# Grouped convolutions as packs of sixteen 32x32 fp32 products, with the stages around them reordered

### What does this kernel compute?

```python
def _L1_cond_ref(x, c, weight, c_weight, bias):      # _L3_cond_ref is the same
    out = lax.conv_general_dilated(x, weight, window_strides=(1,), padding=[(4, 4)],
                                   dimension_numbers=('NCH', 'OIH', 'NCH'), feature_group_count=4)
    ctx = jnp.einsum('nd,od->no', c, c_weight)
    return out + ctx[:, :, None] + bias[None, :, None]

x = x + L0_ffn(mix0(x))     # x W^T + bias + 16 low-rank updates
x = x + L1_ffn(conv1(x))    # top-2 gates over 4 low-rank experts
x = x + L2_ffn(mix2(x))     # x W^T + bias + one adapter per batch
x = x + L3_ffn(conv3(x))    # gelu(h W_in + b) W_out + b, 512 -> 2048 -> 512
```

### What was edited?

A convolution is done in plain fp32 for half of the batches at once. The residual is stored in groups of eight channels, so that after the turn each group (four features x eight channels) fills 32 partitions. Four groups (row tiles) and four pairs of batches (column tiles) give sixteen 32x32 products for a shift, and three shifts make a pack of 48. The windows and the bands are no longer split. The context is computed by 32 small products in the new layout. Splits, sums and copies are put in another order on ScalarE, GpSimd and VectorE; the loads of the pieces keep their order and their waits.

```diff
+GR = P // G      # 32
+GP = G // 2
+BP = HB // G     # 2
-        win = hi_lo("windows", [P, B, P + 2])
-        band = hi_lo("band", [P, 2, SHIFTS, P])
-        res = sb("residual", [P, B, S, C])
+        win = sb("windows", [P, B, P + 2])
+        res = sb("residual", [P, B * G, S, CG])
+        bands = sb("bands", [P, 2, SHIFTS, GR])
...
-            def do_conv(layer, q, terms=(0, 1, 2)):
-                for n in terms:
-                    i, j = TERMS[n]
-                    pe.wait_ge(win_lo if j == "lo" else win_hi, T * layer + q + 1)
-                    for d in range(SHIFTS):
-                        last = product(conv_ps(q), band[i][:, layer, d, :], win[j][:, quad(q), d:d + P],
-                                       n == 0 and d == 0, n == 2 and d == SHIFTS - 1)
+            def do_conv(layer, h):
+                pe.wait_ge(win_kept, T * layer + HT * (h + 1))
+                for d in range(SHIFTS):
+                    for g in range(G):
+                        rows = slice(GR * g, GR * (g + 1))
+                        for pair in range(G):
+                            b = h * HB + BP * pair
+                            last = product(psum[GR * pair:GR * (pair + 1), conv_bank(h, g), 0:BP * P]
+                                           .rearrange("p (b m) -> p b m", b=BP),
+                                           bands[rows, layer, d, :], win[rows, b:b + BP, d:d + P],
+                                           d == 0, d == SHIFTS - 1)
+                last.then_inc(convolved, 1)
...
+            def do_context():
+                for layer in range(2):
+                    cw = first[:, FIRST[("cw1", "cw3")[layer]]].rearrange("p (g f) -> p g f", g=G)
+                    for g in range(G):
+                        for pair in range(G):
+                            last = product(psum[GR * pair:GR * (pair + 1), 0, 0:2 * HALVES * G * BP]
+                                           .rearrange("p (n h g b) -> p n h g b", n=2, h=HALVES, g=G)[:, layer, :, g, :],
+                                           cw[:, g, :],
+                                           condT.rearrange("p (h q b) -> p h q b", h=HALVES, q=G)[:, :, pair, :])
...
TensorE, block 3:
             do_conv(1, 0)
             do_turn(1, x3_done)
+            do_back(1, 0)
+            do_back(1, 1)
             do_conv(1, 1)
-            do_back(1, 0)
-            do_conv(1, 2)
-            do_back(1, 1)
-            do_conv(1, 3)
-            do_back(1, 2)
...
             do_up(0, 0, HB)
+            do_back(1, 2)
             do_back(1, 3)
+            pe.wait_ge(conv3_lo, GP)
             do_up(1, 0, HB)
ScalarE:
-            keep_conv(1)
-            piece_high(down_piece(0), range(0, 2))
...
             keep_feat(0)
-            piece_high(down_piece(0), range(2, 3))
             exp_gates(0)
-            piece_high(down_piece(0), range(3, S))
...
+            for u in range(T):
+                conv3_high(u)
+            piece_high(down_piece(0))
             piece_high(up_piece(1))
             piece_high(down_piece(1))
             later_pieces = {FG: up_piece(2), FG + 2: down_piece(2), 2 * FG: up_piece(3), 2 * FG + 2: down_piece(3)}
             for f in range(FK):
...
GpSimd:
-            pool.wait_ge(x2_lo, 2 * HALVES)
-            for n in range(down_piece(0), PIECES):
+            pool.wait_ge(gated_done, HALVES)
+            pool.wait_ge(agg2_ready, 1)
+            mixing_matrix(nc.gpsimd, 2)
+            link(nc_sum(w_sum[:], raw[:, W2, 0], raw[:, W2, 1], ALU.add))
+            link(nc_sum(w_sum[:], w_sum[:], raw[:, W2, 2], ALU.add))
+            nc_sum(w_sum[:], w_sum[:], raw[:, W2, 3], ALU.add).then_inc(w2_summed, 1)
+            small_low(B2S, *small_b2)
+            for n in range(up_piece(0), PIECES):
                 piece_low(n)
```

More of the change, by code:

```diff
@@ L85 @@
 FIRST, FIRST_W = columns(
[L86 to L90, removed]
+    ("condT", B), ("W0_0", P), ("W0_2", P), ("b0_0", 1), ("b0_2", 1), ("coef", ER), ("scal", ER), ("W1_0", P),
+    ("W1_2", P), ("b1_0", 1), ("b1_2", 1), ("W2_0", MK), ("W2_2", MK), ("b2", 2 * MK), ("in_tile", T), ("place", P),
+    ("cw1", P), ("cw3", P), ("fside", G))
+FIRST_PARTS = {"first": slice(0, FIRST["W2_0"].start), "second": slice(FIRST["W2_0"].start, FIRST["cw1"].start),
+               "third": slice(FIRST["cw1"].start, FIRST_W)}
 MIXP, MIXP_W = columns(("mask", NB), ("bk0", MK), ("bk2", MK), ("wk0", C * MK), ("ident", P), ("adapter", 1), ("of_tile", T),
@@ L200, in program @@
         diag = {part: t[:, 1] for part, t in hid.items()}
-        bias_rows = hid["hi"][0:2 * T, 0]
-        loaded = {n: sem(f"{n}_loaded") for n in ("first", "third", "mix_a", "mix_b", "merge0", "merge1", "xr",
+        bias_rows = hid["hi"][:, 0]
+        loaded = {n: sem(f"{n}_loaded") for n in ("first", "second", "third", "mix_a", "mix_b", "merge0", "merge1", "xr",
                                                   "x0", "x1", "later", "lora", "bands", "ids")}
@@ L247, in program @@
         condT = first[:, FIRST["condT"]]
-        small_bands = bands[:], {k: v[:].rearrange("p n d f -> p (n d f)") for k, v in band.items()}
-        small_loras = lora[:], {k: v[:] for k, v in low2.items()}
+        small_b1 = lora[:, 0:D], {k: v[:, 0:D] for k, v in low2.items()}
+        small_b2 = lora[:, D:LORA_W], {k: v[:, D:LORA_W] for k, v in low2.items()}
         small_a2 = (later[:, LATER["A2"]].rearrange("p (s f) -> p s f", s=S), {k: v[:, :, D:] for k, v in w2.items()})
-        BANDS, A2S, LORAS = 1, 2, 3
+        A2S, B1S, B2S = 1, 2, 3
         def bank_pair(h):
@@ L261, in win_ps, with conv_bank, conv_ps, conv_base @@
             return psum[:, (q + 2) % T, :].rearrange("p (b m) -> p b m", b=NB)
-        def conv_ps(q):
-            return psum[:, 4 + q, :].rearrange("p (b m) -> p b m", b=NB)
+        def conv_bank(h, g):
+            return ((0, 1, 4, 5), (4, 5, 6, 7))[h][g]
+        def conv_ps(h, gp):
+            first_bank = conv_bank(h, 2 * gp)
+            return psum[:, first_bank:first_bank + 2, 0:BP * P].rearrange("p g (b m) -> p g b m", b=BP)
+        def conv_base(gp):
+            return conv_pre[:, gp].rearrange("p (g b) m -> p g b m", g=2)
         def feat_ps(h):
             return psum[:, 2, 0:HT * NF1].rearrange("p (t f) -> p t f", t=HT)
-        def back_ps(q):
-            return psum[:, (q + 2) % T, :].rearrange("p (b j o) -> p b j o", b=NB, j=S)
-        turned_bias = psum[0:2 * T, 3, P:2 * P]
+        def back_ps(u):
+            return psum[:, (u + 2) % T, :].rearrange("p (s b c) -> p s b c", s=S, c=2 * CG)
+        def back_part(u, g, b):
+            return psum[:, (u + 2) % T, :].rearrange("p (s q b g o) -> p q s b g o", s=S, q=G, b=BP, g=2)[:, :, :, b, g, :]
+        def tokens_of(v, u):
+            h, gp = divmod(u, GP)
+            return v.rearrange("p (s h b c) -> p h s b c", s=S, h=HALVES, c=C)[:, h, :, :, 2 * CG * gp:2 * CG * (gp + 1)]
+        turned_bias = psum[:, 3, P:2 * P]
         def sums_ps(s):
-            return psum[:, 2, ROWS // 2 + s * SUM_W:ROWS // 2 + (s + 1) * SUM_W]
+            return psum[:, 5, s * SUM_W:(s + 1) * SUM_W]
         def gatedT_ps(h):
@@ L375, in _ @@
                 load_x(h)
-            load("bands", bands[:])
+            load("bands", bands[:].rearrange("p n d f -> p (n d f)"))
             load_first("third")
@@ L403, in _ @@
             nc.gpsimd.memset(ones, 1.0).then_inc(filled, 1)
-            for part in ("hi", "lo"):
-                for end in (0, P + 1):
-                    nc.gpsimd.memset(win[part][:, :, end:end + 1].bitcast(F32), 0.0).then_inc(filled, 1)
+            for end in (0, P + 1):
+                nc.gpsimd.memset(win[:, :, end:end + 1], 0.0).then_inc(filled, 1)
             nc.gpsimd.memset(midS[:].bitcast(F32), 0.0).then_inc(filled, 1)
+            nc.gpsimd.memset(aggb_four[:], 0.0).then_inc(filled, 1)
             nc_sum = nc.gpsimd.tensor_tensor
@@ L555, in do_z0 @@
                 pe.wait_ge(x_lo if j == "lo" else x_hi, k + 1)
-                for s in range(S):
+                for s in chunks:
                     if k == 0 and n == 0 and s % 2 == 0:
@@ L567, in do_turn @@
                 pe.wait_ge(ready, S * (h + 1))
+                if h:
+                    pe.wait_ge(conv_based, GP if ready is x1_done else T + GP)
                 for b in range(h * HB, (h + 1) * HB):
-                    last = nc.tensor.transpose(win_ps(b // NB)[:, b % NB, :], res[:, b].rearrange("p s c -> p (s c)"),
+                    last = nc.tensor.transpose(win_ps(b // NB)[:, b % NB, :], res[:, b * G:(b + 1) * G].rearrange("p g s c -> p (g s c)"),
                                                ident)
@@ new lines, in do_back @@
+            def do_back(layer, u):
+                pe.wait_ge(conv_based, T * layer + u + 1)
+                for g in range(2):
+                    for b in range(BP):
+                        last = nc.tensor.transpose(back_part(u, g, b), conv_base(u % GP)[:, g, b], ident)
```

(158 more changed lines are left out.)

113 lines of the change are left out of this document (49 added, 64 removed).

### What does the profiler show before the change?

How to read it: one execution, slowest core, us unless ns; L and a number is a source line. 1 busy time by engine, 2 the same in 40 slices (tenths; PEclk the granted TensorE clock), 3 DMA queues, 4 the chain that set the end, 5 groups by cost and what they waited for, 6 DMA issues and landing times.

```text
span 176.3 us, 2419 instructions; the slowest of 8 cores (173.8 to 176.3 us)
## 1 busy us (share of the span) xinstructions
PE 170.9 (97%) x955; PEld 145.1 (82%) x955; DVE 71.7 (41%) x149; ACT 69.7 (40%) x130; POOL 66.4 (38%) x61
## 2 busy tenths in 40 slices
PE   7799999999999999999999999999999999999992
PEld 7546999977899989988997888888888888888881
DVE  1249846985565649776408101111011110111132
ACT  3512645437453622322496216263252732022200
POOL 2030499999350290000099507428073380000000
PEclk9969999999999999999999999999999999999998
DMA  5999987042330006000004350150600000000014
GB/s 171 236 256 347 318 295 263 6 126 115 110 128 4 0 0 238 4 0 0 0 6 123 130 223 0 33 208 0 238 0 0 0 4 0 0 0 0 0 59 178
DMA packets 4106, 16.83 MB, mean 95 GB/s; under 512 B 512, under 2 KB 1280, under 8 KB 2816
## 3 DMA queue, kind: packets, MB, share of 16 engines
q1 hardware_dynamic: 3744, 16.30, 27.7%
q10 hardware_dynamic: 352, 0.40, 0.6%
HBM read 15.64 MB, written 1.05 MB: 95 GB/s over the span
## 4 chain that ended last, share of the span: by engine, by line
PE 94%; DMA 3%; DVE 1%; issue 0%; SPq 0%; DVEq 0%
PE psum L463 89%; DMA merge_pack<-in_merge 3%; PE psum L588 2%; PE psum L569 2%; DVE rows L1221 0%; DVE merge_pack L982 0%; PE psum L639 0%; SPq L348 0%; PE psum L513 0%; DVEq L981 0%
## 5 line engine op out<-in xcount | busy, mean ns | idle before, releaser
L421 POOL TENSOR_TENSOR piece_lo<-piece_raw,piece_hi 128x512 fp32r<-128x512 f32 x36 | 47.6, 1350 | 57.3 <-ACT piece_hi L860 47.4
L1216 DVE TENSOR_TENSOR hidden_lo<-scratch,hidden_hi 128x512 fp32r<-128x512 f32 x16 | 12.8, 802 | 65.9 <-ACT hidden_hi L954 65.9
L949 ACT ACTIVATE scratch<-psum,later_pack 128x512 f32<-128x512 f32 x16 | 11.0, 689 | 45.1 <-PE psum L463 45.1
L463 PE MATMUL psum<-hidden_hi,piece_hi 128*128 128x512 f32 x64 | 25.0, 391 | 0.0
L463 PE MATMUL psum<-hidden_lo,piece_hi 128*128 128x512 f32 x64 | 24.9, 389 | 0.0
L463 PE MATMUL psum<-hidden_hi,piece_lo 128*128 128x512 f32 x64 | 24.9, 389 | 0.0
L463 PE MATMUL psum<-turned_hi,piece_hi 128*128 128x512 f32 (+1 forms) x104 | 23.1, 344 | 0.0
L463 PE MATMUL psum<-turned_lo,piece_hi 128*128 128x512 f32 (+1 forms) x104 | 22.7, 340 | 0.0
L463 PE MATMUL psum<-turned_hi,piece_lo 128*128 128x512 f32 (+1 forms) x104 | 22.7, 340 | 0.0
L860 ACT CAST piece_hi<-piece_raw 128x512 fp32r<-128x512 f32 x36 | 20.0, 619 | 3.4 <-DMA piece_raw<-in_pieces 3.4
L463 PEld LDWEIGHTS psum<-turned_lo,piece_hi 128*128 128x128 f32 x104 | 17.1, 189 | 2.2
(11 more groups left out here) (154 smaller groups left out, 237.2 us busy)
## 6 DMA issues: line engine op xcount, KB each, us to landing
piece_raw<-in_pieces SPq DMA_DIRECT2D x9, 1024.0 KB, 5.7
merge_pack<-in_merge SPq DMA_DIRECT2D x2, 512.0 KB, 6.3
rows<-in_xr SPq DMA_DIRECT2D x1, 1024.0 KB, 11.0
piece_raw<-in_w SPq DMA_DIRECT2D x2, 512.0 KB, 12.6
residual<-in_x SPq DMA_DIRECT2D x2, 512.0 KB, 14.4
lora_pack<-in_lora SPq DMA_DIRECT2D x1, 512.0 KB, 18.7
out<-rows SPq DMA_DIRECT2D x2, 256.0 KB, 2.1
bands<-in_bands SPq DMA_DIRECT2D x1, 384.0 KB, 15.6
```

What stands on the lines that cost most here:

```text
L421: last = nc.gpsimd.tensor_tensor(part["lo"], raw[:, n % RAW_SLOTS, q], part["hi"].bitcast(F32), ALU.subtract)
L463: return nc.tensor.matmul(dst, lhsT, rhs, start=start, stop=stop)
L949: nc.scalar.activation(hidden[:, f % 2], up_ps(f), ACT.Gelu_apprx_tanh, bias=later[:, LATER["interb"]][:, f:f + 1]).then_inc(gelu, 1)
L1216: nc.vector.tensor_tensor(hid["lo"][:, slot], hidden[:, f % 2], hid["hi"][:, slot].bitcast(F32), ALU.subtract).then_inc(hid_lo, 1)
```

### How long did it take before?

| | before |
|---|---|
| median of 3 runs | 178.55 us (178.25 to 178.63) |
| profiled execution's own time | 178.1 us |
| its span on the slowest core | 176.3 us |
| TensorE busy | 170.9 us (97%) |
| VectorE, ScalarE, GpSimd busy | 71.7, 69.7, 66.4 us |
| chain that ended last | TensorE 94%, DMA 3%, VectorE 1% |
| DMA | 16.83 MB, mean 95 GB/s |

### Did it help?

The edit cost 6.8% of the run time.

The changed kernel takes 190.69 us (190.05 to 191.13, 4 runs) against 178.48 us before (178.25 to 178.63, 4 runs): a ratio of 1.0683, 95% interval 1.065 to 1.0716. It is slower by 12.2 us, and outside the range of the prediction (177.5 to 187.0).

A forecast was written before the change was run, and what follows sets the result against it. The prediction took TensorE to bound the kernel, busy 170.9 of 176.3 us. It summed 178.55 - 7 + 2 + 9.1 = 182.6 us and, with some chance of cheaper packs, said 182.0 us, range 177.5 to 187.0.

The forecast's parts named there:

- 5 us saved up to the first up projection: TensorE's stretch up to the first up projection: cheaper convolutions save about 7 us, about 2 us are taken back.
- A pack was priced at 2.6 us: Convolution on TensorE: 2.6 us a pack with issue and weight loads, four packs 10.4 us against 17.6 us for eight quads.
- the 2 us for bubbles and context products: Convolution stage: 32 small context products and bubbles, with less TensorE work to hide under, take back about 2 us.
- 9.1 us are added: Ahead of the first down product: late rounding starts gelu after 13.3 us instead of 4.2 us, so TensorE stalls.
- The rival that the packs would not overlap: Convolution packs: overlapping only by rows or not at all would put the time far above; no separate chance given.

### Why was the prediction wrong in its size and right in its cause?

The direction was right, slower, and the main cause too; the time was missed by 8.7 us (182.0 us said, 190.69 us measured), outside the stated range.

**The cause, as forecast.** The change makes ScalarE round the first down piece only behind the last convolution copy, and the next down piece ahead of the first gelu. That next piece can be loaded only after GpSimd has finished the first, as both use one raw slot. From the start of these roundings to the first gelu the prediction said 13.3 us, against 4.2 us before. The trace shows 13.2 us (0.6 us for the first chunk, 5.05 us of GpSimd, 5.3 us of load, 2.2 us of rounding), and TensorE idle for 9.7 us. Two runs show that this order is the main cause. With the rounding put back early the changed kernel took 180.42 us instead of 190.69 us, and could not be told from the kernel before (179.46 us beside it, ratio 1.0034, 0.9997 to 1.007). With that rounding alone put late, the kernel before took 191.67 us against 179.8 us.

**Step that failed: 5 us saved up to the first up projection.** The profiled core of the changed kernel came there 1.8 us earlier than that of the kernel before, and 1.0 us of this is not the change's: the slowest core before had a low clock in its start (0.79 from 8 to 16 us), and its seven other cores reached the first product with W0 at 19.0 to 20.1 us, the changed kernel's at 19.3 to 20.5 us. From there on only 0.8 us were saved. The packs were not the reason. A pack was priced at 2.6 us and took 2.06 us, so four packs in place of eight quads of 2.1 to 2.2 us save about 9 us. What was mis-sized is the 2 us for bubbles and context products, which take back. New waits of 1.8, 1.5, 0.7, 0.2 and 0.2 us make 4.3 us before rounding, and the context products take 0.6 us, 0.3 us more than before. Two of the eight cores kept a granted clock of 1.00 and took 59.8 us for the stretch against 63.2 to 63.7 us before: 3.4 to 3.9 us saved, so 5.1 to 5.6 us were taken back and not 2 us. On the six others, the slowest among them, the clock fell behind the wait of 1.8 us to the level of 1.2 GHz (0.74 to 0.87 on average from 44 to 57 us), and they took 62.2 to 62.6 us, 2.4 to 2.8 us more; the prediction had no term for this. Sixteen records of the feature products took 3.50 us on the slowest core and 1.97 us on a core of the same execution that stayed at 2.4 GHz, and the first products with W2 were slow as well. That the clock goes with this wait is supported by one more kernel, with the early rounding, 128 unused bytes ahead of the split pieces and one ScalarE copy moved ahead, which cut the wait to 0.8 us: from 44 to 57 us the clock was 1.00 on all eight cores, and the stretch took 58.7 to 59.9 us.

**Step that failed: "9.1 us are added" by the late rounding.** The main term was right and short by 1.1 us. The stretch from the first up to the first down product grew by 10.2 us (18.7 to 20.1 us on the eight cores, 9.1 us before). The chain to the gelu was right; behind it VectorE's first subtraction took 1.52 us, where it took 0.78 us before (why is open), and the up products began 0.5 us earlier relative to the roundings.

**Left out: the clock behind the stall.** The twelve down products after the wait took 4.43 us (102.36 to 106.79) instead of 2.84 us (93.86 to 96.70), at a granted clock of 0.63 over 102.4 to 107.0, that is mostly at the lower level of 1.2 GHz: 1.6 us. The Trainium skill, "TensorE: Matmul & The Clock Gate", section "What's actually happening", has a gate that lets through half or all of the pulses by how busy TensorE has been. The trace agrees: products of 512 columns stand 0.43 us apart behind the wait and 0.23 us elsewhere.

**Left out: where the weights lie.** The change takes away 14,464 bytes a partition ahead of the split pieces, and they move. The same 24 feed-forward products then take 5.60 us instead of 5.44 us at the full clock, 16 times: 2.6 us. With unused tensors of the old sizes put in ahead of the pieces, and also with an unused tensor of only 128 bytes, the 5.44 us came back. With the rounding put back early and these 128 bytes the kernel took 177.18 us, against 180.42 us with the early rounding alone. Nothing in the diff speaks of this, but the removed tensors are in it.

**The sum.** -1.0 us in the start (the low clock of the slowest core before), -0.8 us to the first up product, +10.2 us to the first down product and +4.1 us (1.6 us clock, 2.6 us rhythm) to the end make the 12.6 us between the two profiled spans. The prediction's terms made +4.1 us (-5 and +9.1); it had 3.2 us too much saved, 1.1 us too little for the late rounding, and nothing for the last 4.1 us. The packs themselves are no loss: with the rounding put back and the 128 bytes the ratio to the kernel before is 0.9885 (0.9836 to 0.9935), and with the one copy moved ahead besides 0.9796 (0.9702 to 0.989), a small gain in each case. The rival that the packs would not overlap fell: 96 records of 256 columns in 2.06 us are 0.021 us each, where one after another they would take some 0.24 us, an estimate from twice the distance of the 128-column records of the kernel before (1.95 us for 16). That is an overlap of about eleven. The Trainium skill, same page, section "Measured speedup vs the span model", gives 10.6 times for sixteen tiles; this trace agrees.

### What carries over to other kernels?

When work is moved to a later place in an in-order queue, follow what its end releases: here a rounding freed a buffer for a load whose result the same queue wanted before it would do the next urgent thing, and a chain over GpSimd, a load, ScalarE and VectorE came to stand ahead of a single product. A matmul stream that is made shorter gains only if the other engines' turns still fit under it; count each new wait twice, once for itself and once for the clock that may fall behind it. And when a change removes or adds a buffer, compare the distance of products it does not touch: if it changed at the same granted clock, try a small unused tensor in front of the weights.

### What was not expected of the hardware?

- A shift of all split weights by 128 bytes changes the distance of 512-column fp32r products by 3%: 5.57 to 5.60 us for 24 with the first piece at 82,688 bytes, 5.44 us at 82,816 and at 97,152. The first address is a multiple of 256 and the two others are 128 beyond one, as are the tensors that the products stream (16,512 and 28,800). Whether the multiple itself or its relation to the streamed operand counts stays open; no run moved the streamed tensors or a single piece.
- Behind a wait of 1.8 us the clock fell on some cores of an execution and not on others (0.60 and 1.00 over the same 5 us; six of eight cores in the changed kernel, five of eight with the early rounding and the 128 bytes), though all run the same program and have the same wait. The fall cost up to 2.8 us.
- Sixteen-tile packs of fp32 products went at 0.021 us a record, weight loads included.
- One execution of 594.5 us had TensorE's products take about 3.6 times as long on the profiled core, with a granted clock of 1.0 in the records and the other engines' instructions at their usual length. It did not come again, and its cause is open.
